# An attention output projection finished token tile by token tile, with the first gate and up products of the next feed-forward half between its last transposes

## The chip, the cores and the metric

The kernel runs on the 8 cores of one Trainium2 chip. Each core takes one of the 8 sequences (512 tokens of 512 features) and computes the whole layer for it; the cores exchange nothing. The metric is the device time in microseconds of the slowest core. Engines: PE is TensorE (matrix products and transposes), DVE is VectorE, ACT is ScalarE, POOL is GpSimd, SP issues the DMA transfers.

## What is computed

Three residual steps on each sequence, all in fp32:

```python
x = x + 0.5 * ffn(layernorm(x), w_gate, w_up, w_down)
x = x + attention(layernorm(x), W_q, W_k, W_v, W_o)      # 16 heads of 32, 4 kv heads
x = x + 0.5 * ffn(layernorm(x), w_gate, w_up, w_down)

def ffn(x, w_gate, w_up, w_down):                        # inner width 2048
    h = silu(x @ w_gate) * (x @ w_up)
    return keep_two_largest_of_each_four(h) @ w_down
```

The attention ends with `out @ W_o`, and `x` takes the sum. The same three weight matrices serve both feed-forward halves.

## The kernel before

**Products.** Every fp32 operand of a large product is held as a high part and a low part, and a product is three PE passes: high by high, high by low, low by high (`PASSES`). `xt_hi` and `xt_lo` hold the normalised, transposed tokens; during the attention the same buffers hold the attention's output under the names `o_hi` and `o_lo`.

**Tiles.** The 512 tokens are 4 tiles of 128 (`TILES`). The inner width of a feed-forward half is 4 blocks `u` of 4 column groups `r`, 128 wide. `gate_up(f, u, r)` makes, for half `f`, block `u` and group `r`, the gate product and the up product of all 512 tokens: 2 kinds by 4 chunks `k` of the contraction by 3 passes, 24 matmuls of 512 columns (line 814). Only for the very first group, `(u, r) == (0, 0)`, it works on 256 tokens at a time: 48 matmuls of 256 columns, so that the first two token tiles can start before the last two are there. The result lies in four PSUM banks, two for each parity of `r` (`gu`). ACT applies silu (line 541), DVE multiplies (line 685), ACT takes magnitudes (line 531), and DVE works out which two of four to keep (`compare`, `choose`, `apply`, lines 643 to 672).

**The passage from the attention to the second half.** Per token tile `t` and chunk `c`, `out_products` issues 3 matmuls of 512 columns into bank `t` (line 859). `("out_early", t)` is chunks 0 to 2 (9 matmuls), `("out", t)` is the last chunk (3 matmuls), which needs the last attention chunk. Then, for each tile: DVE adds the bank to the residual (line 767) and takes statistics (lines 616 and 618), POOL makes the inverse deviation and the offset in four small operations (lines 451 to 457), ACT normalises the tile (`tile_norm`, line 517), PE turns it with 4 transposes into bank `4 + t` (`turn`, line 795), ACT copies the high part out (`turned_high`, line 512) and DVE the low part (`turned_low`, line 628).

**What sets the order.** Each engine runs its own in-order instruction stream. All of them walk one list of steps, `MIXER`, and each issues its own part of a step. `mixer_order` builds the list; its end is the hand-written `LAST_STEPS`. A step's name says what each engine does: `add_out` is DVE's addition and statistics and POOL's operations, `norm_out` is ACT's normalisation, `turn_out` is PE's transposes, ACT's high copy and DVE's low copy. After the list every engine runs `ffn(1)`.

**Weights.** A weight piece is 128 x 1024: SP loads it into one of 4 stage slots, ACT writes the high part (line 508), POOL the low part (line 441, for all but two pieces), and the slot is free for piece `n + 4` when the low part is done. `SPLITS` says after which group's silu ACT takes which pieces: in the second half pieces 33, 34 and 35 after the first group, 36 and 37 after the second, 38 after the third. Pieces 35 to 38 are the gate and up weights of block 1, in the buffer `wb`. `wait_weights` lets a product start when its pieces are complete.

Of the kernel before, what the change touches and what calls it, by code (L numbers as in the profile page):

```python
# [18 lines left out]
R = 4  # L19
# [9 lines left out]
def macaron_layer(nc, ident_dram, cos_dram, sin_dram, x_in, weights, x_out):  # L29
# [8 lines left out]
    N = S  # L38
    TILES = S // P
    KC = H // P  # L40
# [18 lines left out]
    def ffn_piece(f, b, q):  # L59
        return FFN_START[f] + b * FFN_PIECES + q  # L60
# [13 lines left out]
    with ctx:  # L74
# [61 lines left out]
        gu = banks[:, 0:4, :].rearrange("p (s k) n -> p s k n", s=2)  # L136
# [38 lines left out]
        xt_lo_done = sem("xt_lo_done")  # L175
# [10 lines left out]
        x_added = sem("x_added")  # L186
# [30 lines left out]
        def weight_slot(b, kind, low):  # L217
            if b % 2 == 0:
                return w0[:, low, kind, :]
            return wb[:, 2 * kind + low, :] if kind < 2 else odd[:, low, :]  # L220
# [12 lines left out]
        def wait_weights(eng, n):  # L233

            by_dve = len([m for m in LOW_BY_DVE if m <= n])
            wait(eng, w_lo_by_dve, by_dve)
            wait(eng, w_lo_by_pool, n + 1 - by_dve)
# [79 lines left out]
        def rotate_rest(eng, p, done):  # L317
# [16 lines left out]
                       ("subtract", 2), ("rotate", 6), ("scores", 3), ("max", 8), ("subtract", 3), ("max_turn", 1),  # L334
                       ("scores", 4), ("max", 9), ("subtract", 4))

        LAST_STEPS = (("out", 0), ("add_out", 0), ("out", 1), ("out", 2), ("out_early", 3), ("norm_out", 0),
                      ("out", 3), ("add_out", 1), ("add_out", 2), ("norm_out", 1), ("add_out", 3), ("turn_out", 0),
                      ("turn_out", 1), ("norm_out", 2), ("norm_out", 3), ("turn_out", 2), ("turn_out", 3))

        SPLIT_W_AT = {1: 0, 2: 1, 5: 2, 6: 3, 9: 4}

        def mixer_order():
            found = list(FIRST_STEPS)
            scores = len([step for step, _ in found if step == "scores"])
            maxima = len([step for step, _ in found if step == "max"])

            def add_maxima():
                nonlocal maxima
                if maxima < MAX_STEPS:  # L350
                    found.append(("max", maxima))
                    maxima += 1

            def add_scores(wanted, with_maxima):
                nonlocal scores
                if scores <= wanted:
                    found.append(("scores", scores))
                    if with_maxima:
                        add_maxima()
                    found.append(("subtract", scores))  # L360
                    scores += 1
                elif with_maxima:
                    add_maxima()

            for j in range(UNITS):
                g, kt = divmod(j, TILES)
                wanted = last_scores(min(j + 1, UNITS - 1))
                turns = kt == TILES - 1 and g < CHUNKS - 1
                if turns:
                    add_maxima()  # L370
                    found += [("max_turn", g + 2), ("sum", j)]
                add_scores(wanted, True)
                found.append(("value", j))
                if turns:
                    found.append(("normalise", g))
                add_scores(wanted, not turns)
                if not turns:
                    found.append(("sum", j))
                if kt == 0 and g > 0:
                    found.append(("o_split", g - 1))  # L380
                if j in SPLIT_W_AT:
                    found.append(("split_w", SPLIT_W_AT[j]))
                if kt == TILES - 2 and g < CHUNKS - 1:
                    assert maxima >= (g + 2) * 2 * TILES
                    found.append(("max_split", g + 2))
            assert scores == SCORE_STEPS and maxima == MAX_STEPS
            found += [("out_early", t) for t in range(TILES - 1)]
            found += [("normalise", CHUNKS - 1), ("o_split", CHUNKS - 1), ("load_silu", 0)]
            return found + list(LAST_STEPS)

# [386 lines left out]
        def _(pe):  # L777
            PASSES = ((0, 0), (0, 1), (1, 0))
            xt, hs, op = (xt_hi, xt_lo), (hs_hi, hs_lo), (o_hi, o_lo)
# [6 lines left out]
            def turn(n, t):  # L786
                pe.wait_ge(xn_done, n * TILES + t + 1)
                if n == 1:

                    pe.wait_ge(h_done, BLOCKS * R)  # L790
                if n == 2:
                    pe.wait_ge(o_taken, CHUNKS)
                    pe.wait_ge(columns_done, CHUNKS)
                for k in range(KC):
                    last = nc.tensor.transpose(turned_bank(n, t)[:, k, :], xn[:, t, k * P:(k + 1) * P], ident[:])
                last.then_inc(xt_turned, 1)

            def gate_up(f, u, r):

                wait(pe, h_done, step_count(f, u, r) - 2)  # L800


                halves = 2 if (u, r) == (0, 0) else 1
                order = [(kind, half) for half in range(halves) for kind in range(2)]
                for kind, half in sorted(order) if f == 0 else order:
                    at = slice(half * N // halves, (half + 1) * N // halves)
                    if r == 0 and u == 0:
                        pe.wait_ge(xt_lo_done, 2 * f * TILES + (half + 1) * TILES // halves)
                    w = [weight_slot(u, kind, low).rearrange("p (k r c) -> p k r c", k=KC, r=R) for low in range(2)]
                    for k in range(KC):  # L810
                        if r == 0 and half == 0 and k % (KC // 2) == 0:
                            wait_weights(pe, ffn_piece(f, u, 2 * kind + k // (KC // 2)))
                        for n, (a, b) in enumerate(PASSES):
                            last = nc.tensor.matmul(gu[:, r % 2, kind, at], w[a][:, k, r, :], xt[b][:, k, at],  # L814
                                                    start=k == 0 and n == 0, stop=k == KC - 1 and n == 2)
                last.then_inc(gu_done, 1)

            def down_products(f, u, r, t):
                w = [weight_slot(u, 2, low)[:, r * H:(r + 1) * H] for low in range(2)]
# [30 lines left out]
            def ffn(f):  # L850
                for u in range(BLOCKS):
                    for r in range(R):
                        gate_up(f, u, r)
                    if u > 0:
                        down(f, u - 1)
# [16 lines left out]
            for step, index in MIXER:  # L872
# [4 lines left out]
                if step == "v":  # L877
# [3 lines left out]
                    at = slice(index * P, (index + 1) * P)  # L881
                    for k in range(KC):
                        for n, (a, b) in enumerate(PASSES):
                            last = nc.tensor.matmul(banks[:, V_BANK, at], xt[a][:, k, at], wkv[b][:, k, P:2 * P],
                                                    start=k == 0 and n == 0, stop=k == KC - 1 and n == 2)
                    last.then_inc(projected_v, 1)
                if step == "project":
# [6 lines left out]
                    w = wkv if chunk == KEYS else wq  # L894
# [77 lines left out]
                    out_products(CHUNKS - 1, index, False).then_inc(out_done, 1)  # L972
                if step == "turn_out":
                    turn(2, index)
            ffn(1)
            for t in range(TILES):
                down_tile(1, t)
# [48 lines left out]
```

## Time and profile before

| | us |
|---|---|
| median of 3 runs of the slowest core | 426.97 (426.78 to 428.7) |
| the profiled execution, its own time | 426.18 |
| its span on the slowest core (core 2) | 424.4 |
| spans of the other seven cores | 421.1 to 423.7 |
| PE busy | 405.6 (96% of the span) |
| DVE, ACT, POOL busy | 227.0, 164.3, 160.7 |
| mean granted PE clock, core 2 | 0.992 of full |

The span runs from the first to the last instruction of the core; the execution's own time is 1.8 us longer. A granted clock of 1.00 is 2.4 GHz and one of 0.50 is 1.2 GHz. Busy time of PE is from the start of a matmul to its modelled end, and successive matmuls overlap, so the spacing of starts says how fast PE works, not the duration of one.

### The profile page before, as it was taken

To read this page: it belongs to the slowest core of one execution; us is meant where nothing else is said; L and a number is where in the kernel's file an instruction comes from. 1 tells how busy PE (TensorE), PEld (TensorE's weight loads), DVE (VectorE), ACT (ScalarE), POOL (GpSimd) and SP (SyncE) were. 2 spreads that over 40 slices of the span, in tenths; PEclk is the share of its full clock that TensorE was granted. 3 is DMA by queue.
4 is the path that set the end of the run, shared out by engine and by line. 5 is a ranking of instruction groups with operands and counts; after the bars stand their busy time and mean duration, and the time that the engine had idled before them with its cause. 6 is when DMAs were issued, how large, how long until landed. Compare 5 with 4: busy or idle time off the path is not lost.

```text
span 424.4 us, 5219 instructions; the slowest of 8 cores (421.1 to 424.4 us)
## 1 busy us (share of the span) xinstructions
PE 405.6 (96%) x2056; PEld 290.8 (69%) x2056; DVE 227.0 (53%) x343; ACT 164.3 (39%) x217; POOL 160.7 (38%) x122
## 2 busy tenths in 40 slices
PE   7899999999999799989999998979999999999997
PEld 6788788888888587542233332459887887888875
DVE  4612937629139938764565640261158097373395
ACT  1644361460362242142255555443525515404311
POOL 3566096580461320241224242031922917704011
PEclk9999999999999989999999999998999999999999
DMA  8856036152141000000302030000440543200002
GB/s 210 259 163 192 25 103 196 44 165 90 35 149 64 1 2 0 0 2 0 100 0 68 34 100 2 0 2 0 155 143 0 176 122 99 101 0 2 0 0 99
DMA packets 9240, 30.81 MB, mean 73 GB/s; under 512 B 1024, under 2 KB 1152, under 8 KB 9216
## 3 DMA queue, kind: packets, MB, share of 16 engines
q1 hardware_dynamic: 9216, 30.48, 23.9%
q8 instruction: 16, 0.26, 0.3%
q14 instruction: 8, 0.07, 0.0%
HBM read 29.43 MB, written 1.05 MB: 72 GB/s over the span
## 4 chain that ended last, share of the span: by engine, by line
PE 66%; DVE 20%; ACT 5%; DMA 4%; POOL 2%; issue 1%; SPq 1%; POOLq 0%; ACTq 0%
PE banks L814 30%; PE banks L822 11%; PE banks L960 7%; PE banks L937 6%; PE banks L913 4%; DMA stage<-weights 4%; DVE h L672 3%; PE banks L898 2%; DVE first L643 2%; PE banks L859 2%; DVE mag L646 2%; PE banks L944 2%; ACT probs L595 1%; POOL odd L441 1%; DVE top L644 1%
## 5 line engine op out<-in xcount | busy, mean ns | idle before, releaser
L441 POOL TENSOR_TENSOR w<-stage,w 128x1024 fp32r<-128x1024 f32 x26 | 64.3, 2492 | 63.3 <-ACT w L508 63.3
L814 PE MATMUL banks<-xt_hi,w 128*128 128x512 f32 (+1 forms) x288 | 83.3, 370 | 1.3 <-DVE w L611 0.5
L814 PE MATMUL banks<-xt_hi,wb 128*128 128x512 f32 x256 | 80.0, 390 | 0.9 <-DVE h L685 0.9
L685 DVE TENSOR_TENSOR h<-h,banks 128x512 f32<-128x512 f32 x32 | 21.9, 686 | 98.3 <-ACT h L541 98.3
L541 ACT ACTIVATE h<-banks 128x512 f32<-128x512 f32 x32 | 19.1, 598 | 122.1 <-PE banks L814 122.1
L814 PEld LDWEIGHTS banks<-xt_hi,w 128*128 128x128 f32 x288 | 53.0, 191 | 11.3 <-DVE w L611 1.0
L738 DVE TENSOR_REDUCE neg_max<-banks 128x2 f32<-128x1024 f32 x32 | 39.0, 1223 | 33.2 <-PE banks L913 33.2
L814 PEld LDWEIGHTS banks<-xt_hi,wb 128*128 128x128 f32 x256 | 48.0, 188 | 11.7 <-DVE h L685 1.7
L814 PE MATMUL banks<-xt_lo,w 128*128 128x512 f32 (+1 forms) x144 | 53.0, 368 | 0.0
L814 PE MATMUL banks<-xt_lo,wb 128*128 128x512 f32 x128 | 49.8, 389 | 0.0
L595 ACT ACTIVATE probs<-banks 128x1024 f32<-128x1024 f32 x32 | 32.4, 1022 | 42.2 <-PE banks L944 42.1
L822 PE MATMUL banks<-odd 128*128 128x512 f32 x192 | 46.8, 402 | 0.7 <-DVE odd L680 0.7
L441 POOL TENSOR_TENSOR odd<-stage,odd 128x1024 fp32r<-128x1024 f32 x8 | 21.4, 2691 | 61.8 <-ACT odd L508 61.8
L822 PE MATMUL banks<-w,odd 128*128 128x512 f32 x192 | 44.2, 389 | 0.0
L822 PEld LDWEIGHTS banks<-odd 128*128 128x128 f32 x192 | 36.7, 193 | 9.6 <-DVE odd L680 1.5
L441 POOL TENSOR_TENSOR wb<-stage,wb 128x1024 fp32r<-128x1024 f32 x17 | 40.6, 2411 | 5.6 <-ACT wb L508 5.6
L822 PEld LDWEIGHTS banks<-w,odd 128*128 128x128 f32 x192 | 36.0, 188 | 7.5
L913 PE MATMUL banks<-mag,h 32*128 32x512 f32 x128 | 33.8, 624 | 1.3 <-DVE h L324 1.0
L937 PE MATMUL banks<-h,mag 32*128 32x512 f32 x128 | 33.1, 635 | 1.1 <-ACT wb L586 1.0
L508 ACT ACTIVATE w<-stage 128x1024 fp32r<-128x1024 f32 x28 | 28.6, 1053 | 14.2 <-DMA stage<-weights 14.2
L814 PEld LDWEIGHTS banks<-xt_lo,w 128*128 128x128 f32 x144 | 27.6, 191 | 4.3
L526 ACT ACTIVATE odd<-h 128x512 fp32r<-128x512 f32 (+1 forms) x40 | 19.8, 543 | 24.0 <-DVE h L672 19.2
(101 smaller groups left out, 510.4 us busy)
## 6 DMA issues: line engine op xcount, KB each, us to landing
stage<-weights SPq DMA_DIRECT2D x53, 512.0 KB, 4.6
residual<-tokens SPq DMA_DIRECT2D x4, 256.0 KB, 4.0
out<-residual SPq DMA_DIRECT2D x4, 256.0 KB, 2.1
cos<-cosines SPq DMA_DIRECT2D x1, 256.0 KB, 9.7
sin<-sines SPq DMA_DIRECT2D x1, 256.0 KB, 10.7
ident<-identity SPq DMA_DIRECT2D x1, 64.0 KB, 5.8
```

The source lines that it names most:

```text
L441: pool.tensor_tensor(piece_home(n, 1), stage[:, n % SLOTS, :], piece_home(n, 0).bitcast(FP32), ALU.subtract).then_inc(w_lo_by_pool, 1)
L508: act.activation(piece_home(n, 0), stage[:, n % SLOTS, :], ACT.Copy).then_inc(w_hi_done, 1)
L526: act.activation(hs_hi[:, r, at], h[u % 2][:, r, at], ACT.Copy).then_inc(hs_hi_done, 1)
L541: act.activation(h[u % 2][:, r, :], gu[:, r % 2, 0, :], ACT.Silu).then_inc(silu_done, 1)
L595: act.activation(probs[:, unit % RING, 2 * pair:2 * pair + 2, :], pair_banks(pair_of(step, index)), ACT.Exp, scale=SCALE).then_inc(exp_don ...
L685: dve.tensor_tensor(h[u % 2][:, r, :], h[u % 2][:, r, :], gu[:, r % 2, 1, :], ALU.mult).then_inc(h_done, 1)
L738: dve.tensor_reduce(neg_max[:, g % 2, t, 2 * pair:2 * pair + 2], pair_banks(pair_of(step, index)), AX.X, ALU.max, negate=True).then_inc(ma ...
L814: last = nc.tensor.matmul(gu[:, r % 2, kind, at], w[a][:, k, r, :], xt[b][:, k, at], start=k == 0 and n == 0, stop=k == KC - 1 and n == 2)
L822: last = nc.tensor.matmul(y[:, t, :], hs[a][:, r, at], w[b], start=u == 0 and r == 0 and n == 0, stop=u == LAST and r == R - 1 and n == 2)
L913: last = nc.tensor.matmul(pair_banks(n)[:, i, :], queries[rows, g, t * P:(t + 1) * P], keys[rows, :], start=True, stop=True)
L937: nc.tensor.matmul(pair_banks(n)[:, i, :], keys[rows, kt * P:(kt + 1) * P], queries[rows, g, :], start=True, stop=False)
L960: last = nc.tensor.matmul(banks[rows, bank, :], left, probs[:, index % RING, i, :], start=kt == 0, stop=kt == TILES - 1)
```

## The change

`LAST_STEPS` is written anew, the third `out_early` moves into it, and the first two groups of the second half are done in two places: their first 256 tokens as new steps `("gate", index)`, each 12 matmuls of 256 columns (one kind of one group), and the second 256 tokens where the whole group was before. The function body of the products is moved to `gate_up_part`. Steps 0 and 1 write banks 0 and 1, steps 2 and 3 banks 2 and 3, where output tiles 2 and 3 stand until DVE has added them, hence the wait on `x_added`.

```diff
-        LAST_STEPS = (("out", 0), ("add_out", 0), ("out", 1), ("out", 2), ("out_early", 3), ("norm_out", 0),
-                      ("out", 3), ("add_out", 1), ("add_out", 2), ("norm_out", 1), ("add_out", 3), ("turn_out", 0),
-                      ("turn_out", 1), ("norm_out", 2), ("norm_out", 3), ("turn_out", 2), ("turn_out", 3))
+        LAST_STEPS = (("out", 0), ("add_out", 0), ("out", 1), ("add_out", 1), ("out_early", 2), ("out", 2),
+                      ("norm_out", 0), ("turn_out", 0), ("add_out", 2), ("out_early", 3), ("norm_out", 1),
+                      ("turn_out", 1), ("out", 3), ("add_out", 3), ("gate", 0), ("norm_out", 2), ("turn_out", 2),
+                      ("gate", 1), ("norm_out", 3), ("turn_out", 3), ("gate", 2), ("gate", 3))
...
-            found += [("out_early", t) for t in range(TILES - 1)]
+            found += [("out_early", t) for t in range(TILES // 2)]
...
+                begun = f == 1 and u == 0 and r < 2
+                halves = 2 if begun or (u, r) == (0, 0) else 1
+                order = [(kind, half) for kind in range(2) for half in range(1 if begun else 0, halves)]
+                for kind, half in order:
+                    last = gate_up_part(f, u, r, kind, half, halves)
                 last.then_inc(gu_done, 1)
+
+            def gate_up_part(f, u, r, kind, half, halves):
+                at = slice(half * N // halves, (half + 1) * N // halves)
+                if u == 0 and (r == 0 or halves == 2):
+                    pe.wait_ge(xt_lo_done, 2 * f * TILES + (half + 1) * TILES // halves)
...
+                if step == "gate":
+                    r, kind = divmod(index, 2)
+                    if index == 2:
+
+                        pe.wait_ge(x_added, 2 * TILES)
+                    gate_up_part(1, 0, r, kind, 0, 2)
```

**PE, from the last output products to the first gate products.** `w0` with `xt_hi` or `xt_lo` is the output projection at line 859 (865 in the new file) and the gate and up product at line 814 (820); `h0` with `ident` is a transpose. Before:

```order
L859 MATMUL banks<-w0,xt_hi 128x512 x2
L859 MATMUL banks<-w0,xt_lo 128x512
L795 MATMUL banks<-ident,h0 128x128 x16
L814 MATMUL banks<-xt_hi,w0 128x256
L814 MATMUL banks<-xt_lo,w0 128x256
L814 MATMUL banks<-xt_hi,w0 128x256 x2
```

Now, from the first transposes to the first products of `("gate", 0)`:

```order
L796 MATMUL banks<-ident,h0 128x128 x4
L865 MATMUL banks<-w0,xt_hi 128x512 x2
L865 MATMUL banks<-w0,xt_lo 128x512
L865 MATMUL banks<-w0,xt_hi 128x512 x2
L865 MATMUL banks<-w0,xt_lo 128x512
L865 MATMUL banks<-w0,xt_hi 128x512 x2
L865 MATMUL banks<-w0,xt_lo 128x512
L796 MATMUL banks<-ident,h0 128x128 x4
L865 MATMUL banks<-w0,xt_hi 128x512 x2
L865 MATMUL banks<-w0,xt_lo 128x512
L820 MATMUL banks<-xt_hi,w0 128x256
L820 MATMUL banks<-xt_lo,w0 128x256
```

The 16 transposes stood together behind all output products; now tile 0's stand ahead of the early products of tile 3, tile 1's ahead of its last ones, and tiles 2 and 3 follow after 12 gate or up products each.

**DVE, the same stretch.** Line 767 (768) is the addition of a tile, 616 and 618 (617 and 619) its statistics, 628 (629) the low part of a turned tile. Before, with the first tile's three rows left off:

```order
L767 TENSOR_TENSOR residual<-residual,banks 128x512
L616 BN_STATS stats<-residual 128x6
L618 BN_AGGR moments<-stats 128x2
L767 TENSOR_TENSOR residual<-residual,banks 128x512
L616 BN_STATS stats<-residual 128x6
L618 BN_AGGR moments<-stats 128x2
L628 TENSOR_TENSOR xt_lo<-banks,xt_hi 128x4x128 x4
```

Now, from the second tile's addition:

```order
L768 TENSOR_TENSOR residual<-residual,banks 128x512
L617 BN_STATS stats<-residual 128x6
L619 BN_AGGR moments<-stats 128x2
L629 TENSOR_TENSOR xt_lo<-banks,xt_hi 128x4x128
L768 TENSOR_TENSOR residual<-residual,banks 128x512
L617 BN_STATS stats<-residual 128x6
L619 BN_AGGR moments<-stats 128x2
L629 TENSOR_TENSOR xt_lo<-banks,xt_hi 128x4x128
L768 TENSOR_TENSOR residual<-residual,banks 128x512
L617 BN_STATS stats<-residual 128x6
L619 BN_AGGR moments<-stats 128x2
L629 TENSOR_TENSOR xt_lo<-banks,xt_hi 128x4x128 x2
```

The additions of tiles 2 and 3 now each stand behind the low part of an earlier turned tile.

**ACT.** It normalised tiles 0 and 1, copied both, then normalised tiles 2 and 3 and copied both. Now it alternates:

```order
L518 ACTIVATE h0<-residual,offset,rstd 128x512
L513 ACTIVATE xt_hi<-banks 128x4x128
L518 ACTIVATE h0<-residual,offset,rstd 128x512
L513 ACTIVATE xt_hi<-banks 128x4x128
L518 ACTIVATE h0<-residual,offset,rstd 128x512
L513 ACTIVATE xt_hi<-banks 128x4x128
L518 ACTIVATE h0<-residual,offset,rstd 128x512
L513 ACTIVATE xt_hi<-banks 128x4x128
L542 ACTIVATE h0<-banks 128x512
```

Each high copy of a turned tile stands ahead of the next tile's normalisation, and the silu of the first group behind all eight.

## Rows read from the trace of the kernel before

**Rows 1.** Busy time by stretch: PE, PEld, DVE, ACT, POOL, PE clock, DMA, GB/s.

```profile
262.00:271.00 9.00, 8.88 (x62) 2.36 (x58) 0.00 (x0) 3.92 (x5) 0.00 (x0) 1.00 0.00 0
...
282.00:287.20 5.20, 2.89 (x17) 2.01 (x16) 3.57 (x8) 3.98 (x6) 2.48 (x10) 0.87 0.02 3
287.20:290.00 2.80, 2.80 (x18) 2.80 (x17) 1.25 (x2) 0.60 (x1) 0.00 (x0) 0.63 0.00 0
290.00:300.00 10.00, 10.00 (x62) 8.96 (x61) 0.69 (x1) 3.78 (x5) 4.18 (x2) 1.00 0.02 3
```

**Rows 2.** Timeline of PE, 271 to 290: start, us, engine, line, operation [idle before].

```profile
271.01 0.74 PE L859 MATMUL banks<-w,xt_hi 128*128 128x512 f32 x2
...
275.27 0.61 PE L859 MATMUL banks<-w,xt_hi 128*128 128x512 f32 x2
...
281.84 0.40 PE L859 MATMUL banks<-w,xt_lo 128*128 128x512 f32 x1
...
282.07 0.60 PE L795 MATMUL banks<-ident,h 128*128 128x128 f32 x4
...
285.53 2.10 PE L795 MATMUL banks<-ident,h 128*128 128x128 f32 x8 [1.39 <-ACT h L517]
...
287.28 0.56 PE L814 MATMUL banks<-xt_hi,w 128*128 128x256 f32 x1
...
289.14 0.46 PE L814 MATMUL banks<-xt_hi,w 128*128 128x256 f32 x2
```

**Rows 3.** Timeline of DVE and ACT in the same stretch.

```profile
274.39 0.69 DVE L315 TENSOR_TENSOR xt_lo<-mag,xt_hi 128x512 fp32r<-128x512 f32 x1 [0.70 <-ACT xt_hi L604]
...
278.19 0.69 DVE L767 TENSOR_TENSOR residual<-residual,banks 128x512 f32<-128x512 f32 x1 [3.10 <-PE banks L859]
...
279.74 0.65 DVE L767 TENSOR_TENSOR residual<-residual,banks 128x512 f32<-128x512 f32 x1
...
281.10 0.82 ACT L517 ACTIVATE h<-residual,offset,rstd 128x512 f32<-128x512 f32 x1 [5.22 <-POOL offset L457]
...
282.62 0.81 ACT L517 ACTIVATE h<-residual,offset,rstd 128x512 f32<-128x512 f32 x1 [0.71 <-POOL offset L457]
```

**Rows 4.** Timeline of PE, 24 starts of 256 columns apart, clock at 1.00.

```profile
290.15 0.28 PE L814 MATMUL banks<-xt_lo,w 128*128 128x256 f32 x1
...
293.03 0.28 PE L814 MATMUL banks<-xt_lo,w 128*128 128x256 f32 x1
```

**Rows 5.** Timeline of the passage into the attention: one tile turned and copied.

```profile
158.15 0.60 PE L795 MATMUL banks<-ident,h 128*128 128x128 f32 x4
158.50 0.36 PE L898 MATMUL banks<-xt_hi,w 128*128 128x256 f32 x1
...
158.78 0.60 ACT L512 ACTIVATE xt_hi<-banks 128x512 fp32r<-128x512 f32 x1 [1.57 <-PE banks L795]
...
159.41 0.69 DVE L628 TENSOR_TENSOR xt_lo<-banks,xt_hi 128x512 fp32r<-128x512 f32 x1 [1.47 <-ACT xt_hi L512]
```

**Rows 6.** Timeline of ACT: the silu of the second half's third group.

```profile
305.10 0.60 ACT L541 ACTIVATE h<-banks 128x512 f32<-128x512 f32 x1 [1.58 <-PE banks L814]
```

**Rows 7.** Timeline of POOL, DVE and PE: low parts of weights, first comparison of a block.

```profile
300.55 9.48 POOL L441 TENSOR_TENSOR wb<-stage,wb 128x1024 fp32r<-128x1024 f32 x4
...
312.99 1.23 DVE L643 TENSOR_TENSOR first<-mag 128x1024 bf16<-128x1024 f32 x1 [1.13 <-ACT mag L531]
...
321.83 0.50 PE L814 MATMUL banks<-xt_hi,wb 128*128 128x512 f32 x1 [0.45 <-DVE h L685]
...
339.10 2.40 POOL L441 TENSOR_TENSOR w<-stage,w 128x1024 fp32r<-128x1024 f32 x1 [0.22 <-ACT w L508]
...
340.00 2.58 DVE L643 TENSOR_TENSOR first<-mag 128x1024 bf16<-128x1024 f32 x1 [5.63 <-ACT mag L531]
```

**Rows 8.** Busy time by stretch, columns as in rows 1, passage into the attention.

```profile
150.00:152.00 2.00, 2.00 (x6) 1.56 (x5) 0.65 (x1) 0.81 (x1) 0.10 (x1) 0.50 0.00 0
```

**Rows 9.** Chain of waits, the same passage: start, us, what.

```profile
148.63 4.36 PE banks L822 x12
```

More of the change, by code:

```diff
@@ L800, in gate_up @@
                 wait(pe, h_done, step_count(f, u, r) - 2)
[L803 to L815, printed above, removed]
@@ L816, in gate_up @@
-                last.then_inc(gu_done, 1)
+                begun = f == 1 and u == 0 and r < 2
[3 more added lines that the diff above has]
+                    last = gate_up_part(f, u, r, kind, half, halves)
+                last.then_inc(gu_done, 1)
+            def gate_up_part(f, u, r, kind, half, halves):
+                at = slice(half * N // halves, (half + 1) * N // halves)
+                if u == 0 and (r == 0 or halves == 2):
+                    pe.wait_ge(xt_lo_done, 2 * f * TILES + (half + 1) * TILES // halves)
+                w = [weight_slot(u, kind, low).rearrange("p (k r c) -> p k r c", k=KC, r=R) for low in range(2)]
+                for k in range(KC):
+                    if r == 0 and half == 0 and k % (KC // 2) == 0:
+                        wait_weights(pe, ffn_piece(f, u, 2 * kind + k // (KC // 2)))
+                    for n, (a, b) in enumerate(PASSES):
+                        last = nc.tensor.matmul(gu[:, r % 2, kind, at], w[a][:, k, r, :], xt[b][:, k, at],
+                                                start=k == 0 and n == 0, stop=k == KC - 1 and n == 2)
+                return last
```

## The prediction

> **What bounds the kernel now.** PE is busy nearly all of the span, so a change pays only where it removes a pause of PE or a stretch at low clock. I read the busy time by stretch first: around the attention's end the one with a hole is 282.0 to 287.2, PE busy 2.89 of 5.20 us, followed by 2.8 us at a granted clock of 0.63 before it is 1.00 again [rows 1]. The timeline says why [rows 2, 3]. PE starts tile 0's transposes at 282.07, right behind its last output product, and the first gate product at 287.28. Between them stand only four tiles' transposes, each waiting for a tile that DVE, POOL and ACT still prepare: DVE adds tile 0 at 278.19 and tile 1 at 279.74 (1.55 us a tile), and ACT normalises tile 0 from 281.10, 2.91 us after its addition began.
>
> How much is lost? At full clock, 30 starts of 512 columns from 275.27 to the last output product are 0.2266 us apart (29 intervals, 6.57 us) [rows 2], a start of 256 columns 0.120 (24 in 2.88 us) [rows 4]; a tile's transposes occupy PE 0.35 us (158.15 to 158.50) [rows 5]. A PE that never paused would need, from 275.27 to the silu of the second half's third group: 30 output products 6.80, 4 turns 1.40, 48 products of 256 columns 5.76, 48 of 512 10.88, and 0.19 for the last one's drain and the handoff, in all 25.03, so silu at 300.30. It is at 305.10 [rows 6]: 4.8 us lost. Of that, 5.21 − 1.40 = 3.81 are pauses, and about 0.9 is the low clock after them (8 intervals from 287.28 to 289.14 take 1.86 us, not 0.96) [rows 2].
>
> **The change, part by part.** I rebuild PE's queue in the new order on the clock of this trace, with everything up to 275.27 left alone.
>
> 1. *Early products of tile 2 moved behind tile 1's last ones.* Tile 0's output is ready 9 × 0.2266 = 2.04 us earlier, so its addition starts at 276.15 and its normalisation ends at 276.15 + 2.91 + 0.82 = 279.88. PE has 18 output products until 275.27 + 4.08 = 279.35, and turns start 0.15 after ACT's end (281.92, 282.07) [rows 2, 3]: 280.03. **Pause 0.68.** The condition, that the attention's last low part is there, holds with 0.19 to spare: DVE has it at 274.39 + 0.69 = 275.08 [rows 3].
> 2. *Turn 0, then 9 early products of tile 3.* 280.38, then 282.42. ACT copies tile 0's high part 0.63 after the turn's start, DVE its low part 0.63 later for 0.69 [rows 5]: done by 281.95. Only then may DVE add tile 2, which stands behind it; before, it was added at 278.19 + 2 × 1.55 = 281.3. This is the added wait: queued behind it are the additions and statistics of tiles 2 and 3, and POOL, ACT and PE wait for those.
> 3. *Turn 1 and the last products of tile 3.* ACT normalises tile 1 after the copy, until about 282.0: no pause. PE 282.77, then 283.45. Tile 1's low part is done at 282.42 + 0.63 + 0.63 + 0.69 = 284.37; tile 3 is added then, not at 282.8 as before.
> 4. *Gate step 0* needs that low part: it starts at 284.45. **Pause 1.00.** 12 × 0.12 = 1.44: 285.89. Turn 2: tile 2 normalised at 281.95 + 2.88 + 0.82 = 285.65, no pause: 286.24. *Gate step 1*: 287.68.
> 5. *Turn 3*: tile 3 normalised at 284.35 + 3.69 = 288.04, 1.6 us later than now; with the handoff 288.19. **Pause 0.51.** 288.54.
> 6. *Gate steps 2 and 3, the second 256 tokens of two groups*: 24 + 48 = 72 starts of 256 columns, 8.64 us: 297.18. Tile 3's low part, at 288.19 + 1.95 = 290.1, is ahead of its use at 291.4. Group 2 then is 5.44, its silu at 297.18 + 5.44 + 0.19 = 302.8.
>
> The split of the second group adds, by the rows, 48 × 0.120 − 24 × 0.2266 = 0.32 us, and that is in step 6. The Trainium skill ("TensorE: Matmul & The Clock Gate", Back-to-back issue gap) gives an isolated gap of columns over 2.4 GHz plus 2.5 ns; as an estimate by that page the split costs 0.06 and the gain would be 0.26 larger, but this trace spaces both widths about 11 ns wider, so the rows decide.
>
> Against 305.10 this is 2.3 us earlier. As a sum: 4.8 lost before, 2.19 of pauses and 0.32 of extra starts after. The low clock I cost at nothing: the three pauses of 2.2 us are now spread over 9 us of dense work, where before 3.8 us of pauses came in 5.2. If that cover is gone, it costs what the first rival says.
>
> *What is behind.* From here PE's work is unchanged and its later waits hang on its own results: the next pause of PE, 0.45 at 321.83, is for DVE, which waits for the silu of group 3 [rows 7], and moves with it. What does not move is the weights: the first group's silu, which ACT's splits stand behind, comes no sooner (its second 256 tokens end at 294.26), so POOL still finishes the four pieces of block 1 at 300.55 + 9.48 + 0.2 = 310.2 [rows 7]. PE now reaches block 1 at 308.1 instead of 310.4 (a group after the third's end) and needs the fourth piece 18 products later, at 312.2: 2.0 us to spare. DVE's first comparison moves to 310.6, 0.4 behind POOL's end. Costed at nothing, with that thin cover.
>
> **Sum.** The profiled execution was 426.18 (span 424.4): 423.9 by the sum. It was 0.8 under the median of 426.97; from the median I forecast **424.7**, 0.54% faster. A measurement of this kernel can tell about 0.5% (2.1 us) from no change, so the sum lies almost on that line. Handoffs around the ring PE, ACT, DVE, PE are read from single rows; 0.1 to 0.15 more at each of six gives 0.8 less, and a ring so quick that the first pause vanishes gives 0.7 more. The forecast's own range is 423.9 to 425.5.
>
> **The rivals.**
> - *The clock still falls once in the broken stretch.* For it: in the passage into the attention, also made of turns and short waits, PE ran at 0.50 [rows 8], and there 12 products of 512 columns took 4.36 us rather than 2.72 [rows 9]. Against: the stretch 262 to 271, cut into short groups that wait for ACT, kept 1.00 at 8.88 busy of 9.00 [rows 1]. Price between 0.9 [rows 2] and 1.64 [rows 9]; nearest are the 256-column rows, but a ring at low clock also lengthens its pauses, so 1.3: gain 1.0, **426.0**. The same page (A second HAM failure mode) warns of this order: groups that cycle through PSUM banks with small idles between them can make the clock oscillate. Chance 0.13.
> - *Weights late.* If POOL's fourth piece ends after DVE has begun its comparison, DVE pays: with POOL active it took 2.58 us, alone 1.23 [rows 7]. Decides from 0.4 us of lateness. Gain 2.3 − 1.35, **426.0**. Chance 0.10.
> - *The ring at low clock: slower.* The output products, turns and gate steps 0 and 1 are now links of the ring that prepares tile 3. If the clock falls as soon as the first pause, early products of tile 3, turn 1, its last products and gate steps 0 and 1 (2.04 + 0.35 + 0.68 + 1.44 + 1.44 = 5.95 us) all double and delay the additions behind them: up to 426.97 − 2.3 + 5.95 = **430.6**. It ends slower than before once more than 2.3 of the 5.95 are run at half speed. Against it: the work in between is dense. Chance 0.04.
> - *The change does not do what it says:* tile 3 is the one that matters, and its normalisation is 1.6 us later; without cover by the gate steps nothing is won. For it: that lateness. Against it: PE has 2.9 us of gate products ahead of it. **426.9**, chance 0.03.
>
> **How the numbers follow.** Forecast 0.70. The likeliest time is 424.7. A good half of the forecast's range lies beyond the 0.5% line at 424.8, so faster by over 0.5% has 0.46, slower by over 0.5% 0.03 (most of the ring's chance), and within 0.5% the remaining 0.51. The range takes in both cases at 426.0 with some margin and leaves out the slower one: 423.5 to 426.5.
>
> **What would show it.** Right: in the changed profile, PE's first gate product starts 13.4 us after the first output product (before: 287.28 − 271.01 = 16.3 [rows 2]); PE has pauses of 0.7, 1.0 and 0.5 us ahead of turn 0, gate step 0 and turn 3; the clock is 1.00 all along from the attention's end; the silu of the third group comes 31.8 us after the first output product at line 865 (34.1 before [rows 2, 6]). From that silu to the end of the span the distance stays 424.4 − 305.1 = 119.3. Wrong: a clock of 0.50 anywhere in the stretch; a comparison of over 2 us beside POOL's pieces for block 1; a pause ahead of turn 1 or 2; a distance to the end longer by over half a microsecond.

## The result, and the profile after

The changed kernel takes 425.16 us (median of 16 runs, 423.64 to 427.03) against 427.31 for the kernel before on the same chips; the ratio is 0.9951, 95% interval 0.9934 to 0.9967, so about 2.1 us or 0.49% faster. Here and below the ratios leave out a few runs at 442 us and more that are of a slower state, four of the 16 of before among them, whose other 12 have a median of 426.99. On a second chip, beside the experiments, the ratio was 0.9940 (0.9916 to 0.9964). The forecast was 424.7 and 0.54%. The profiled execution took 424.38 us, its span 422.6, both 1.8 below those of before.

The spans and clocks of the cores (last two columns: span, mean granted clock), of the changed kernel:

```profile
core 0: 418.8 us, clock 1.000
...
core 2: 422.1 us, clock 0.992
...
core 4: 422.6 us, clock 0.992
core 5: 419.2 us, clock 1.000
core 6: 419.7 us, clock 1.000
```

Before, the fastest core was at 421.1 and none had a clock of 1.000; now three have it. The slowest is core 4. The timeline of its PE through the passage, in the columns of [rows 2], where core 4's first output product starts at 271.78, 0.77 later than that of [rows 2]:

```profile
271.78 0.73 PE L865 MATMUL banks<-w,xt_hi 128*128 128x512 f32 x2
...
279.88 0.39 PE L865 MATMUL banks<-w,xt_lo 128*128 128x512 f32 x1
280.69 0.66 PE L796 MATMUL banks<-ident,h 128*128 128x128 f32 x4 [0.42 <-ACT h L518]
...
283.26 0.60 PE L796 MATMUL banks<-ident,h 128*128 128x128 f32 x4
...
284.16 0.40 PE L865 MATMUL banks<-w,xt_lo 128*128 128x512 f32 x1
285.27 0.39 PE L820 MATMUL banks<-xt_hi,w 128*128 128x256 f32 x1 [0.71 <-DVE xt_lo L629]
...
286.81 0.60 PE L796 MATMUL banks<-ident,h 128*128 128x128 f32 x4
287.17 0.36 PE L820 MATMUL banks<-xt_hi,w 128*128 128x256 f32 x1
...
288.57 0.28 PE L820 MATMUL banks<-xt_hi,w 128*128 128x256 f32 x1
288.90 0.66 PE L796 MATMUL banks<-ident,h 128*128 128x128 f32 x4
289.32 0.36 PE L820 MATMUL banks<-xt_hi,w 128*128 128x256 f32 x1
```

With 0.77 added, the prediction had turn 0 at 280.80, turn 1 at 283.19, gate step 0 at 285.22, turn 2 at 286.66, gate step 1 at 287.01, turn 3 at 288.96 and gate step 2 at 289.31. No start is more than 0.16 off. The pauses are another matter. (The idle times in brackets run from a matmul's modelled end; the prediction's run from where the next matmul could have started, and are longer.) Measured the prediction's way, with 0.227 us for a start of 512 columns and 0.120 for one of 256, they are 0.58, 0.88 and 0.21 us where 0.68, 1.00 and 0.51 were forecast: 1.67 in place of 2.19. The work between them takes that much longer, since each group of matmuls begins with one or two wider starts (9 early products take 2.16 us, not 2.04, and gate step 0 takes 1.54, not 1.44). PE still waits at all three places, so the longer work only shortened the pauses. The busy time by stretch of the same core, columns as in [rows 1]:

```profile
282.00:284.00 2.00, 2.00 (x13) 1.65 (x12) 1.95 (x3) 0.79 (x2) 0.00 (x0) 1.00 0.00 0
284.00:286.00 2.00, 1.29 (x9) 0.85 (x8) 1.65 (x5) 0.97 (x2) 1.02 (x4) 1.00 0.00 0
286.00:288.00 2.00, 2.00 (x20) 2.00 (x19) 0.72 (x2) 0.89 (x2) 1.02 (x4) 1.00 0.04 8
```

The clock stays at 1.00 where [rows 1] had 0.87 and 0.63. Last, the timeline of DVE, ACT and POOL, answering to [rows 3, 6, 7]:

```profile
276.91 0.69 DVE L768 TENSOR_TENSOR residual<-residual,banks 128x512 f32<-128x512 f32 x1 [1.06 <-PE banks L865]
278.45 0.65 DVE L768 TENSOR_TENSOR residual<-residual,banks 128x512 f32<-128x512 f32 x1
282.62 0.68 DVE L768 TENSOR_TENSOR residual<-residual,banks 128x512 f32<-128x512 f32 x1
...
285.14 0.68 DVE L768 TENSOR_TENSOR residual<-residual,banks 128x512 f32<-128x512 f32 x1
...
303.18 1.06 ACT L509 ACTIVATE wb<-stage 128x1024 fp32r<-128x1024 f32 x1 [2.95 <-DMA stage<-weights]
304.15 0.58 ACT L542 ACTIVATE h<-banks 128x512 f32<-128x512 f32 x1
...
309.14 0.60 ACT L542 ACTIVATE h<-banks 128x512 f32<-128x512 f32 x1 [0.94 <-PE banks L820]
...
301.71 9.46 POOL L442 TENSOR_TENSOR wb<-stage,wb 128x1024 fp32r<-128x1024 f32 x4
...
311.59 1.23 DVE L644 TENSOR_TENSOR first<-mag 128x1024 bf16<-128x1024 f32 x1 [1.13 <-ACT mag L532]
```

The four additions come where they were forecast (tile 3 at 285.14, predicted 284.35 + 0.77). One sign that the prediction named did not come out: the third group's silu was to come 31.8 us after the first output product and comes at 32.4 on this core (31.9 to 32.4 over the eight), with 118.5 us from there to the end in place of 119.3. In ACT's queue a weight piece stands ahead of this silu; ACT waits 2.95 us for its transfer, which lands no sooner than before, and so the silu says nothing of PE any more. Here it delays nothing, since the fourth group's silu, at 309.14, waits for PE again (predicted 302.8 + 5.44 + 0.77 = 309.0). POOL's four pieces end at 311.17, 0.42 before DVE's comparison at 311.59, which takes 1.23: the thin cover held.

For that reason I measure a kernel from here on by two other distances on each of its 8 cores, read from the trace: **D4**, from the start of the first output product to the fourth group's silu, and **T**, from that product to the end of the span. The expectations that follow speak of D, up to the third group's silu; I compare them with D4 less one group, 5.44 us.

| kernel | D4, us | T, mean | cores at 0.50 in the passage |
|---|---|---|---|
| before | 39.30 to 39.76 | 153.10 | 8 of 8 |
| changed | 37.35 to 37.39 | 150.82 | 0 of 8 |

The change takes 2.28 us off T, where the sum said 2.3; 2.13 of it are in D4 (means 39.49 and 37.36), and T − D4 goes from 113.6 to 113.5. That the slowest core gained only 1.8 in the profiled pair lies ahead of the change, at its first output product: 271.01 before, 271.78 after. This is taken up below.

### The profile page after: what moved, and what is told of

It reads as the page before. It is cut to its first block, busy times and chain, and to the rows that moved or that the text cites. A ratio compares the mean times of both kernels' runs of the same rounds, so it can differ in the third digit from the quotient of the medians.

```text
span 422.6 us, 5269 instructions; the slowest of 8 cores (418.8 to 422.6 us)
## 1 busy us (share of the span) xinstructions
PE 405.2 (96%) x2080; PEld 291.2 (69%) x2080; DVE 227.2 (54%) x343; ACT 164.2 (39%) x217; POOL 161.0 (38%) x122
## 4 chain that ended last, share of the span: by engine, by line
PE 75%; DVE 16%; ACT 5%; DMA 2%; issue 1%; POOL 0%; SPq 0%; POOLq 0%
PE banks L820 36%; PE banks L828 14%; PE banks L966 7%; PE banks L943 6%; PE banks L919 4%; PE banks L904 3%; DMA stage<-weights 2%; PE banks L865 2%; PE banks L950 2%; ACT probs L596 1%; DVE first L644 1%; DVE h L673 1%; DVE mag L647 1%; DVE top L645 1%; DVE keep L666 1%
## 5 line engine op out<-in xcount | busy, mean ns | idle before, releaser
L820 PEld LDWEIGHTS banks<-xt_hi,w 128*128 128x128 f32 x304 | 54.4, 189 | 10.6 <-DVE xt_lo L629 1.6
L820 PE MATMUL banks<-xt_lo,w 128*128 128x512 f32 (+1 forms) x152 | 54.0, 356 | 0.0
L596 ACT ACTIVATE probs<-banks 128x1024 f32<-128x1024 f32 x32 | 32.4, 1023 | 42.2 <-PE banks L950 42.2
L820 PEld LDWEIGHTS banks<-xt_lo,w 128*128 128x128 f32 x152 | 28.7, 189 | 4.0
```

What stands on the lines that cost most here:

```text
L596: act.activation(probs[:, unit % RING, 2 * pair:2 * pair + 2, :], pair_banks(pair_of(step, index)), ACT.Exp, scale=SCALE).then_inc(exp_don ...
```

## The experiments

### The order without the gate products

The changed kernel's order, with its gate steps taken out and the first groups made as before:

```diff
...
-                      ("turn_out", 1), ("out", 3), ("add_out", 3), ("gate", 0), ("norm_out", 2), ("turn_out", 2),
-                      ("gate", 1), ("norm_out", 3), ("turn_out", 3), ("gate", 2), ("gate", 3))
...
+                      ("norm_out", 1), ("turn_out", 1), ("out", 3), ("add_out", 3), ("norm_out", 2),
+                      ("turn_out", 2), ("norm_out", 3), ("turn_out", 3))
```

> The new order of output products, additions and turns, without the gate steps (the first group is made as in the kernel before). D is the distance from the first output product (out of w and xt_hi) to the silu of the second half's third group: mean 34.0 us over the cores before, 32.0 in the changed kernel. My theory (the ring makes tile 3 late by 1.6 us, and only the gate products cover it): D 34.4 if the clock stays up, up to 35.7 with a stretch at 1.2 GHz, so 0.4 to 1.7 us slower than before. Rival (the earlier additions are what wins): D below 33.3, faster than before by over 0.7 us.

Measured: ratio 1.0065 (1.0045 to 1.0086), T 155.31, 2.2 us more than before, D4 41.4 to 42.4, the low clock on all 8 cores. PE's turns on its slowest core, timeline:

```profile
280.59 0.66 PE L796 MATMUL banks<-ident,h 128*128 128x128 f32 x4 [0.41 <-ACT h L518]
...
283.17 0.60 PE L796 MATMUL banks<-ident,h 128*128 128x128 f32 x4
...
286.29 0.66 PE L796 MATMUL banks<-ident,h 128*128 128x128 f32 x4 [1.82 <-ACT h L518]
...
288.81 1.11 PE L796 MATMUL banks<-ident,h 128*128 128x128 f32 x4 [1.86 <-ACT h L518]
```

Turn 0 is as early as in the changed kernel, and turn 3 as late (288.81): its 0.66 has become 1.11 since the clock is down. The earlier additions alone win nothing; they only work because gate products stand in these two pauses. It came out slower than I expected: D4 − 5.44 is 36.0 to 37.0, not up to 35.7. On four cores the low clock began before turn 3 and lengthened the way to it too (36.5 to 37.0). On the other four it began behind the start of turn 3, and they have 36.0: a low stretch costs more than the 1.3 us that I had put for it, as the next run shows.

### The gate products without the order

The old order, with the gate steps placed between its last turns:

```diff
+        LAST_STEPS = (("out", 0), ("add_out", 0), ("out", 1), ("out", 2), ("out_early", 3),
...
+                      ("add_out", 3), ("turn_out", 0), ("turn_out", 1), ("norm_out", 2), ("norm_out", 3),
+                      ("gate", 0), ("turn_out", 2), ("gate", 1), ("turn_out", 3), ("gate", 2),
+                      ("gate", 3))
```

> The old order of output products, additions and the first two turns, with the four gate steps between and behind turns 2 and 3. My theory: pauses of PE of 1.1 us ahead of turn 1 and 1.7 us ahead of gate step 0, D 32.5 if the clock stays up, 33.4 to 33.8 if it falls after these pauses: 0.5 to 1.8 us slower than the changed kernel, faster than before or level with it. Rival (gate products alone carry the gain): D 32.0, as fast as the changed kernel.

Measured: ratio 0.9980 (0.9965 to 0.9994), T 152.74. It splits by core. On two cores the clock stays up: D4 38.15 (expected 32.5 + 5.44 = 37.9). On six it falls: D4 39.5 to 39.7. A core of each kind, PE's pauses on core 0 and the stretches of core 4:

```profile
283.70 0.65 PE L797 MATMUL banks<-ident,h 128*128 128x128 f32 x4 [0.82 <-ACT h L519]
285.81 0.38 PE L821 MATMUL banks<-xt_hi,w 128*128 128x256 f32 x1 [1.46 <-DVE xt_lo L630]
```

```profile
282.00:286.00 4.00, 1.73 (x14) 1.37 (x13) 2.89 (x7) 3.41 (x5) 2.10 (x9) 1.00 0.02 4
286.00:289.50 3.50, 3.50 (x20) 3.50 (x19) 0.69 (x1) 0.60 (x1) 0.00 (x0) 0.52 0.00 0
```

The program is the same on both cores; the one whose clock falls loses 1.5 us, where 0.9 to 1.3 were expected, and so T is 1.9 us above the changed kernel's, just outside the 0.5 to 1.8 on record. Neither half of the change does what both do together.

### Filler in the old kernel's pauses

What is the clock alone worth? The kernel before, with idle matmuls that read an old buffer into a free bank:

```diff
                 if step == "turn_out":
                     turn(2, index)
+                    keep_warm({0: 4, 1: 6, 2: 2}.get(index, 0))
```

> The kernel before with 12 idle matmuls of 512 columns in PE's pauses: 4 behind turn 0, 6 behind turn 1, 2 behind turn 2; they compute nothing that is used. Theory: the pauses stay, the clock does not fall after them, and that alone gives back 1.0 to 1.3 us: D 32.8, 1.0 to 1.3 us faster than before. Rival (the low clock costs only the 0.9 us or less that its 8 slow starts show, or the clock falls whatever PE does in the pauses): D 33.1 or more.

Measured: D4 38.26 to 38.30 on all 8 cores, thus 32.8 without the fourth group, T 151.75, no low clock, ratio 0.9966 (0.9949 to 0.9984). PE's timeline and stretches on core 0:

```profile
282.58 1.17 PE L784 MATMUL banks<-wb 128*128 128x512 f32 x4
283.65 0.66 PE L795 MATMUL banks<-ident,h 128*128 128x128 f32 x4
284.06 1.63 PE L784 MATMUL banks<-wb 128*128 128x512 f32 x6
285.70 0.66 PE L795 MATMUL banks<-ident,h 128*128 128x128 f32 x4
286.11 0.71 PE L784 MATMUL banks<-wb 128*128 128x512 f32 x2
286.67 0.66 PE L795 MATMUL banks<-ident,h 128*128 128x128 f32 x4
287.08 0.36 PE L814 MATMUL banks<-xt_hi,w 128*128 128x256 f32 x1
```

```profile
282.00:287.20 5.20, 5.19 (x31) 3.77 (x30) 3.63 (x9) 3.97 (x7) 2.64 (x10) 1.00 0.00 0
287.20:290.00 2.80, 2.80 (x26) 2.80 (x25) 1.32 (x2) 0.60 (x1) 0.00 (x0) 1.00 0.00 0
```

Turns 0 to 2 come no earlier, the clock is 1.00 where [rows 1] had 0.63, and 26 matmuls fit where 18 did. So of the 2.28 us, 153.10 − 151.75 = 1.35 is the low clock, and the other 0.93 is pauses filled with work. A pair of kernels in which no clock falls in either passage gives the same for the pauses alone, 0.94 (the last section of the experiments).

### One group instead of two

The changed kernel with gate steps 0 and 1 only:

```diff
-                      ("gate", 1), ("norm_out", 3), ("turn_out", 3), ("gate", 2), ("gate", 3))
...
+                      ("norm_out", 2), ("turn_out", 2), ("gate", 1), ("norm_out", 3), ("turn_out", 3))
...
-                begun = f == 1 and u == 0 and r < 2
+                begun = f == 1 and u == 0 and r < 1
```

> The changed kernel with gate steps 0 and 1 alone: the second group is made whole, in 24 matmuls of 512 columns, behind the first. Theory: without steps 2 and 3 PE waits about 1.6 us for tile 3's low part ahead of the second 256 tokens, and saves 0.32 us of extra starts: D 33.3, 1.3 us slower than the changed kernel, no low clock. Rival (the split of the second group costs as much as it covers): D within 0.3 us of 32.0.

Measured: seven cores have D4 38.78 to 38.81, thus 33.3; core 1 has 40.27, with the clock down, which I had not expected. T is 152.45, and the ratio, 0.9980 (0.9958 to 1.0001), does not tell it from the kernel before. The second pause on core 0, and the stretches of core 1:

```profile
289.65 0.36 PE L820 MATMUL banks<-xt_hi,w 128*128 128x256 f32 x1 [1.50 <-DVE xt_lo L629]
```

```profile
287.00:290.00 3.00, 2.13 (x17) 1.69 (x15) 0.83 (x2) 2.00 (x3) 0.49 (x2) 1.00 0.03 5
290.00:294.00 4.00, 3.30 (x16) 3.33 (x17) 0.55 (x1) 0.00 (x0) 0.00 (x0) 0.61 0.00 0
```

The second group's first half costs 0.3 us of extra starts and covers this wait for tile 3's low part, 1.7 us from where the next product could have started: 1.4 net, the 38.78 − 37.36 of D4.

### The changed kernel again, and three variants beside it

> The changed kernel again, on the same chip as the three beside it: 0.4 to 0.6% faster than before; D (first output product to the silu of the second half's third group) 32.0 us on every core whose clock stays up.

Ratio 0.9940 (0.9916 to 0.9964), D4 37.35 to 37.38 on seven cores and 37.78 on one, T 150.88, no low clock in the passage. The one, core 7, is late by its weights. Its ACT:

```profile
306.36 1.06 ACT L509 ACTIVATE wb<-stage 128x1024 fp32r<-128x1024 f32 x1 [2.63 <-DMA stage<-weights]
...
308.27 0.58 ACT L542 ACTIVATE h<-banks 128x512 f32<-128x512 f32 x1
```

The fourth group's silu stands behind a weight piece whose transfer came late, and T of this core is 151.19, 0.4 more than that of most. The prediction looked for late weights at POOL's fourth piece only; ACT's queue is the second place where they can cost.

**One move.** Tile 2's addition ahead of tile 0's low part:

```diff
-                      ("norm_out", 0), ("turn_out", 0), ("add_out", 2), ("out_early", 3), ("norm_out", 1),
...
+                      ("out", 2), ("add_out", 2), ("norm_out", 0), ("turn_out", 0), ("out_early", 3),
```

> The changed kernel with one move: tile 2's addition and statistics ahead of tile 0's low part on DVE, so the wait that the change adds in front of tile 2 is gone. Theory: nothing hangs on tile 2, since tile 3's addition waits for its own last output products and for tile 1's low part: D 32.0, no difference from the changed kernel beyond 0.2 us. Rival (the additions behind the low parts are the cost of the change, as point 2 of the prediction has it): D lower by 0.5 us or more.

Measured: D4 37.35 to 37.39, T 150.86, ratio 0.9944 (0.9922 to 0.9965): no difference. DVE on core 4, in time order:

```profile
280.60 0.69 DVE L769 TENSOR_TENSOR residual<-residual,banks 128x512 f32<-128x512 f32 x1 [0.27 <-PE banks L866]
...
284.80 0.69 DVE L630 TENSOR_TENSOR xt_lo<-banks,xt_hi 128x512 fp32r<-128x512 f32 x1 [1.82 <-ACT xt_hi L514]
285.41 0.68 DVE L769 TENSOR_TENSOR residual<-residual,banks 128x512 f32<-128x512 f32 x1
```

Tile 2 is added 2.3 us earlier than 282.62 + 0.27 (this core's first output product is 0.27 later), and tile 3, at 285.41, not a hundredth earlier, since it waits for tile 1's low part. The wait that the change added in front of tile 2 costs nothing.

**Additions ahead, turns together.** From the same idea, a better order:

```diff
+        LAST_STEPS = (("out", 0), ("out", 1), ("add_out", 0), ("out_early", 2), ("norm_out", 0),
+                      ("add_out", 1), ("out", 2), ("out_early", 3), ("add_out", 2), ("norm_out", 1),
+                      ("turn_out", 0), ("turn_out", 1), ("out", 3), ("gate", 0), ("norm_out", 2),
+                      ("gate", 1), ("add_out", 3), ("norm_out", 3), ("turn_out", 2), ("gate", 2),
+                      ("turn_out", 3), ("gate", 3))
```

> Another order of the same steps: tile 2 is added ahead of tile 0's low part, turns 0 and 1 stand together behind all early products, gate steps 0 and 1 follow the last output products together, turns 2 and 3 come later. Theory: one pause of 1.2 us ahead of gate step 0 takes the place of the three of 2.0 us, and D is 31.3, 0.7 us below the changed kernel. Rival (a single longer pause behind two turns lets the clock fall, or tile 3 gets late): D 32.0 or more.

Measured: D4 36.88 to 36.90 (31.46 without the fourth group, 0.46 below the changed kernel, not 0.7), T 150.33, ratio 0.9929 (0.9903 to 0.9955). PE has one bracketed wait left in the whole passage:

```profile
285.30 0.38 PE L821 MATMUL banks<-xt_hi,w 128*128 128x256 f32 x1 [0.87 <-DVE xt_lo L630]
```

**Every group in halves.**

```diff
-                halves = 2 if begun or (u, r) == (0, 0) else 1
+                halves = 2 if f == 1 or (u, r) == (0, 0) else 1
```

> The changed kernel with every one of the second half's 16 groups made in matmuls of 256 columns: 14 groups more than in the changed kernel, 24 matmuls of 512 columns turned into 48 of 256 in each. By the rows of the trace (0.120 us and 0.2266 us a start) 0.32 us each, 4.5 us in all. By the isolated gap of the Trainium skill (TensorE: Matmul & The Clock Gate, Back-to-back issue gap), an estimate by that page, 0.06 us each, 0.8 us in all.

Measured in one execution: T 154.61, 3.79 more than the changed kernel, 0.27 us a group; inside D4, which holds two of the 14, 37.96 to 37.99, 0.30 a group. The rows' 0.32 was right to 0.05 us. The 0.06 estimated from the Trainium skill ("TensorE: Matmul & The Clock Gate", Back-to-back issue gap) does not hold in this chain of weight loads and products; the measurement decides.

### The slowest core is drawn ahead of the change

In the two traces of the changed kernel the first output product starts at 268.0 to 269.0 on cores that kept their clock, at 269.6 to 270.9 on those with one low stretch ahead of it and at 271.2 to 272.6 on those with two. Core 2 has two, both in the passage into the attention:

```profile
147.00:150.50 3.50, 3.50 (x12) 2.82 (x11) 1.29 (x3) 2.11 (x3) 1.25 (x6) 0.51 0.00 0
...
167.60:171.00 3.40, 3.40 (x9) 2.65 (x9) 1.36 (x2) 0.00 (x0) 0.00 (x0) 0.50 0.00 0
```

The metric is the slowest of eight draws. So I filled these two pauses as well, in the filled kernel before, in the changed kernel and in the better order:

```diff
+            def fill(bank, times):
+                for _ in range(times):
+                    nc.tensor.matmul(banks[:, bank, :], xt_hi[:, 0, 0:P], xt_hi[:, 0, :], start=True, stop=True)
...
                 if step == "turn":
+                    if index == 0:
+                        pe.wait_ge(h_done, BLOCKS * R)
+                        fill(0, 8)
                     turn(1, index)
...
                     last.then_inc(projected_v, 1)
+                    if index == TILES - 1:
+                        fill(5, 4)
```

> The filler of the third experiment, and the same in the passage into the attention: 8 idle matmuls of 512 columns ahead of its first turn and 4 behind the last v product. Theory (what sets the slowest core is how many stretches at 1.2 GHz it draws, none, one or two ahead of the output projection and one behind it): no core falls at all, the first output product starts at 268 us on every core (now 268 to 272), the end comes 151.8 after it, and the kernel takes about 421.8 us, 1.2% faster than before. Rival (the early falls cost nothing, since DVE and ACT are late there anyway): 425.3, as in the third experiment.

> The changed kernel with the same two fillers in the passage into the attention. Theory: no core falls, the end comes 150.8 after the first output product at 268: about 420.9 us, 1.4% faster than before. Against the filled kernel before beside it 0.9 to 1.0 us faster: that is what the pauses alone are worth. Rival (early falls cost nothing): 424.9.

> The order of the fifth experiment with the two fillers in the passage into the attention: 150.3 after 268, about 420.4 us, 1.5% faster than before, the fastest of the three beside it by 0.4 to 0.5 us.

Measured, on one chip against 427.27 us:

| kernel | median | ratio (95%) | D4 | T, mean |
|---|---|---|---|---|
| before, filled | 423.63 | 0.9913 (0.9885 to 0.9940) | 38.26 to 38.30 | 151.77 |
| changed, filled | 422.33 | 0.9877 (0.9855 to 0.9898) | 37.33 to 37.36 | 150.82 |
| better order, filled | 422.18 | 0.9877 (0.9855 to 0.9899) | 36.89 to 36.93 | 150.34 |

No core fell in either passage, T is as expected to 0.1, and the cores close up. The changed kernel beats the filled kernel before by 0.94 us in T, as expected (0.9 to 1.0), and by 1.3 in the medians. In the last kernel's trace the spans are 418.8 to 420.7 us.

All three are 1.4 to 1.8 us slower than I had written. The rest is at the kernel's start, which I had left out: the first output product starts at 268.3 to 270.7, and on core 7 of the filled kernel before (and on core 6 of the changed one) the clock was down there as well, while the first weights came in:

```profile
12.00:16.90 4.90, 2.80 (x15) 2.03 (x14) 2.90 (x4) 3.15 (x5) 1.95 (x1) 1.00 0.92 268
16.90:20.30 3.40, 3.40 (x18) 3.34 (x17) 2.96 (x3) 2.50 (x3) 2.38 (x1) 0.50 0.86 255
```

On core 1 of the better order no clock fell, and PE waited longer for the first weights:

```profile
15.84 0.36 PE L825 MATMUL banks<-xt_hi,w 128*128 128x256 f32 x1 [1.75 <-POOL w L443]
```

The better order, filled, beats the kernel before by 1.2% and the changed kernel by about 0.6% (0.9877 against 0.9940, on different chips). Between it and the changed kernel, filled, the medians do not decide (0.15 us), T does (0.48 us in the mean, and every core of the one lies below every core of the other).

## Why the prediction was right

- **What bounds.** The 4.8 us lost before were read correctly as pauses plus low clock. The split was off: the filler shows 1.35 us for the clock, where I had 0.9 from the 8 slow starts. The last turns were slow as well: with filler the first gate product comes 15.88 us after the first output product and not 16.27 [rows 2], so about 0.4 of what I had called pauses (3.81) was low clock.
- **Points 1 to 6, the rebuilt queue.** Every start is within 0.16 us of the forecast on the core's own clock, and the sum of 2.3 us is 2.28 in T. The lost time after is made up otherwise than I wrote: the pauses are 1.67 us and not 2.19, and the missing 0.5 is in wider starts at the head of each group of matmuls. The sum holds all the same because PE still waited ahead of turn 0, gate step 0 and turn 3: the additions, normalisations and copies set these starts, and for those the times were right.
- **Point 2 named a wait that is harmless.** Tile 2 behind tile 0's low part is there (282.62), but removing it changes D4 by nothing. The chain that counts runs from turn 1 over tile 1's low part to tile 3's addition, as point 3 of the prediction has it.
- **The split** was 0.32 by the rows, measured 0.27 to 0.30.
- **The third group's silu** was the wrong sign to name. The prediction did not see ACT's weight piece in front of it; in this trace the silu came up to 0.6 us later than forecast, while the fourth group's silu and the end came in time.
- **Costed at nothing.** The low clock: none on 24 core traces of this order (the changed kernel twice, and the one move), whose longest pause is 0.9 us; the nearest relatives of the change, with pauses of 1.5 us and more, did fall, on 1, 6 and 8 of 8 cores. The Trainium skill ("TensorE: Matmul & The Clock Gate", A second HAM failure mode) warns of a clock that swings when products cycle through banks with small idles between them; these 24 traces do not show it. The weights: 0.4 us of cover ahead of the comparison, as computed, and on one core of the second trace 0.4 us lost in ACT's queue, which the prediction had not looked at. What is behind: T − D4 changes by 0.15 us.
- **The rivals.** "The change does not do what it says" rested on a tile 3 that is ready late. It is late, and the gate products cover it: the order without them is 2.2 us slower than before. On four cores of that same run the clock fell inside the ring, so the slower rival's mechanism is real, and the gate products are what keeps it away. The first rival's price for one fall, 1.3 us, was a little low: 1.35 with the filler, and 1.4 to 1.5 between cores of one run, are measured.
- **From T to the metric.** The forecast took the gain of one core for the gain of the slowest. That was right to 0.2 us here (2.1 measured), but the step was not argued: the slowest core is the one with most low stretches ahead of the passage, and the change leaves that draw as it was. It is also why runs of the changed kernel scatter over 3.4 us while D4 scatters over 0.04, but for the one core with late weights.

What is open: what decides which core falls at a given pause of 1.5 to 1.9 us. The cores run the same instructions with the same pauses, and some fall and others don't.

## What to carry to other kernels

Rebuild an in-order queue by hand on the starts of one trace: durations, handoffs and the new order gave each start of the passage to 0.2 us, though not the length of each pause, nor which of the added waits would matter: that took a run of its own. When several pauses of TensorE stand close together, fill them with later work that is ready for half of the data, and order the small steps so that the cover is there when the latest tile is awaited; either half of that alone was worth little or cost time. If no work is ready, idle matmuls in the pauses give back what the clock would take (1.35 us here, and some 2 us for each low stretch ahead of it), and a multi-core kernel gains more than its mean from it, since the metric takes the core with most low stretches.

## What I had not expected of the hardware

- The same pauses on 8 cores (all lengths here as in the brackets of the rows): after a pause of 1.50 us (one group) 1 core of 8 showed 0.50, after 0.82 and 1.46 (gate products alone) 6 of 8, after two of more than 1.8 (order alone) 8 of 8. A core that falls loses 1.4 to 1.5 us in the passage and about 2 us in the passage into the attention.
- In the passage into the attention PE idles for 0.95 us ahead of matmuls that use 32 rows, and five of eight cores of the changed kernel's trace were at 0.50 right behind that (two to seven in the other traces without filler there). In the passage out of it a pause of 0.87 us, in the better order, let the clock fall on none of 16 core traces. Whether the length, the 32 rows or what stood ahead makes the difference is not shown. Four idle matmuls in that pause, with eight in the one before it, ended it on all 24 core traces.
